# Masked attention with a residual norm: adjacency loaded by whole tiles, and three small buffers made one

## The diff under test

The adjacency comes in whole tiles of 128 x 2048 in a ring of three (24 KB a partition where five halves took 20 KB); GpSimd still makes masks by halves in a ring of eight. A load waits until both halves of the tile in its place are clamped. `x_even` and `xT` become views of `o_sb`, with new waits in GpSimd: the scaling of a group's rows waits for the store of the result that was there, and the norm for the product of a later group. The turning of the first three blocks of rows goes ahead in SyncE's order: behind tiles 6, 8 and 9 in place of 8, 9 and 10; all later ones stay behind tile C + 8.

```diff
-    P_RING, ROW_RING, ADJ_RING, X_RING = 3, 3, 5, 3
+    P_RING, ROW_RING, ADJ_RING, MASK_RING, X_RING = 3, 3, 3, 2 * TILES, 3
...
-        adj_sb = sb("adj_sb", [P, ADJ_RING, HALF], i32)
-        mask = sb("mask", [P, 2 * TILES, HALF], bf16)
+        adj_sb = sb("adj_sb", [P, ADJ_RING, COLS], i32)
+        mask = sb("mask", [P, MASK_RING, HALF], bf16)
...
-        x_even = sb("x_even", [P, TILES, D], f32)
-        xT = sb("xT", [P, TILES * P], f32)
...
         o_sb = sb("o_sb", [P, TILES, D], f32)
+        x_even, xT = o_sb, o_sb[:].rearrange("p t d -> p (t d)")
...
-            def load_adj(m):
-                if m >= ADJ_RING:
-                    sp.wait_ge(clamped, m - ADJ_RING + 1)
-                n, part = divmod(m, 2)
+            def load_adj(n):
+                if n >= ADJ_RING:
+                    sp.wait_ge(clamped, 2 * (n - ADJ_RING + 1))
...
-                load_adj(2 * n)
-                load_adj(2 * n + 1)
-                if n >= 8:
-                    turn_rows(n - 8)
+                load_adj(n)
+                for C in range(N_TILES - 8):
+                    if n == min((3 * C + 13) // 2, C + 8):
+                        turn_rows(C)
...
             def make_mask(m):
-                pool.wait_ge(adj_in[m % ADJ_RING], 16 * (m // ADJ_RING + 1))
-                wait(pool, s_used, m - 2 * TILES + 1)
+                n, part = divmod(m, 2)
+                if part == 0:
+                    pool.wait_ge(adj_in[n % ADJ_RING], 16 * (n // ADJ_RING + 1))
+                wait(pool, s_used, m - MASK_RING + 1)
...
             def even_rows(g):
...
-                    pool.wait_ge(turned, turn_of["x", g - 1] + 1)
+                    pool.wait_ge(turned, turn_of["q", g - 1] + 1)
+                    wait(pool, stored, 16 * (g - 2))
...
             def normalize(g):
                 pool.wait_ge(stats_ready, TILES * (g + 1))
                 wait(pool, stored, 16 * g)
+                pool.wait_ge(turned, turn_of["q", min(g + 2, GROUPS - 1)] + 1)
```

More of the change, by code:

```diff
@@ L224, in load_x @@
                 sp.dma_start(x_res[:, g % X_RING], of).then_inc(xres_in[g % X_RING], 16)
-            def load_adj(m):
-                if m >= ADJ_RING:
-                    sp.wait_ge(clamped, m - ADJ_RING + 1)
-                n, part = divmod(m, 2)
+            def load_adj(n):
+                if n >= ADJ_RING:
+                    sp.wait_ge(clamped, 2 * (n - ADJ_RING + 1))
                 U, i = divmod(n, TILES)
                 g, h = divmod(U, THIRDS)
-                at = h * COLS + part * HALF
-                sp.dma_start(adj_sb[:, m % ADJ_RING],
-                             adj[(g * TILES + i) * P:(g * TILES + i + 1) * P, at:at + HALF]).then_inc(adj_in[m % ADJ_RING], 16)
+                sp.dma_start(adj_sb[:, n % ADJ_RING],
+                             adj[(g * TILES + i) * P:(g * TILES + i + 1) * P, h * COLS:(h + 1) * COLS]
+                             ).then_inc(adj_in[n % ADJ_RING], 16)
             def turn_rows(C):
@@ L283, in make_mask @@
             def make_mask(m):
-                pool.wait_ge(adj_in[m % ADJ_RING], 16 * (m // ADJ_RING + 1))
-                wait(pool, s_used, m - 2 * TILES + 1)
-                half_mask = mask[:, m % (2 * TILES)]
-                nc.gpsimd.tensor_scalar(half_mask, adj_sb[:, m % ADJ_RING], 1.0, 0.0, ALU.min, ALU.max).then_inc(clamped, 1)
+                n, part = divmod(m, 2)
+                if part == 0:
+                    pool.wait_ge(adj_in[n % ADJ_RING], 16 * (n // ADJ_RING + 1))
+                wait(pool, s_used, m - MASK_RING + 1)
+                half_mask = mask[:, m % MASK_RING]
+                nc.gpsimd.tensor_scalar(half_mask, adj_sb[:, n % ADJ_RING, part * HALF:(part + 1) * HALF], 1.0, 0.0, ALU.min, ALU.max).then_inc(clamped, 1)
                 pool.wait_ge(clamped, m + 1)
@@ L368, in product_of_x @@
                     pe.wait_ge(w_in, 16)
-                nc.tensor.matmul(b[:], w_sb[:], xT[:], start=True, stop=True).then_inc(turned, 1)
+                nc.tensor.matmul(b[:], w_sb[:], xT, start=True, stop=True).then_inc(turned, 1)
             def turn_k(j):
@@ L473, in copy_xT @@
                     act.wait_ge(turned, turn_of["q", g - 1] + 1)
-                nc.scalar.copy(xT[:], bank("x", g)[:]).then_inc(xT_ready, 1)
+                nc.scalar.copy(xT, bank("x", g)[:]).then_inc(xT_ready, 1)
             def q_high(g):
@@ L620, in add_mask @@
                 cols = slice(part * 2 * CH, (part + 1) * 2 * CH)
-                nc.vector.tensor_tensor_reduce(out=scores[:, U % 2, i, cols], in0=S[pair % 2][:], in1=mask[:, pair % (2 * TILES)],
+                nc.vector.tensor_tensor_reduce(out=scores[:, U % 2, i, cols], in0=S[pair % 2][:], in1=mask[:, pair % MASK_RING],
                                                scale=1.0, scalar=before, op0=ALU.add, op1=ALU.max,
```

## What the kernel has to compute

```
scores = where(adj > 0, (x @ weight) @ input.T, -2**32 + 1)
atten  = softmax(scores / 0.07, axis=1)
y      = x + atten @ input
out    = (y - mean(y)) / sqrt(var(y) + 1e-5)      # by row
```

## Where the time went without the edit

| | before |
|---|---|
| median of 3 runs | 966.67 us (965.46 to 967.34) |
| the profiled execution: own time, span | 966.53 us, 964.7 us |
| PE busy | 924.5 us (96%) |
| DVE busy | 875.0 us (91%) |
| POOL busy | 709.8 us (74%) |
| ACT busy | 650.5 us (67%) |
| chain that ended last | PE 77%, DVE 13%, issue 7%, ACT 2%, DMA 0%, POOL 0% |
| adjacency loads | 288 of 512 KB, 5.0 us from issue to landing |
| turning of rows by DMA | 144, 6.9 us from issue to landing |

### Profiler output for the unedited kernel

How to read it: one execution, slowest core, us unless ns; L and a number is a source line. 1 busy time by engine, 2 the same in 40 slices (tenths; PEclk the granted TensorE clock), 3 DMA queues, 4 the chain that set the end, 5 groups by cost and what they waited for, 6 DMA issues and landing times.

```text
span 964.7 us, 15722 instructions
## 1 busy us (share of the span) xinstructions
PE 924.5 (96%) x4926; PEld 508.1 (53%) x4926; DVE 875.0 (91%) x1641; ACT 650.5 (67%) x827; POOL 709.8 (74%) x699
## 2 busy tenths in 40 slices
PE   2789999999999999999999999999999999999995
PEld 1345555555555555555555555555555555555553
DVE  6898899899899899999999999989989989989985
ACT  2676766667666776766776766777666766667772
POOL 2998676976877877877787787687697687787620
PEclk9989999999999999999999999999999999999998
DMA  9699999999999999999999999999999999999953
GB/s 296 195 231 252 264 264 265 237 251 260 237 257 269 242 272 251 253 260 269 258 257 258 259 271 247 253 258 271 268 238 252 268 246 273 264 239 260 201 95 66
DMA packets 360131, 237.03 MB, mean 246 GB/s; under 512 B 304624, under 2 KB 323184, under 8 KB 360048
## 3 DMA queue, kind: packets, MB, share of 16 engines
q1 hardware_dynamic: 360048, 236.03, 101.3%
HBM read 157.35 MB, written 3.15 MB: 166 GB/s over the span
## 4 chain that ended last, share of the span: by engine, by line
PE 77%; DVE 13%; issue 7%; ACT 2%; DMA 0%; DVEq 0%; POOL 0%; POOLq 0%; ACTq 0%; SPq 0%
PE O L429 11%; PE O L431 11%; PE O L430 11%; PE S L411 10%; PE S L413 10%; PE S L412 10%; PE T L388 10%; DVE scores L621 5%; DVE rows L656 3%; DVE acc L671 1%; PE T L395 1%; PE T L369 1%; ACT scores L489 1%; DVE v_low L595 1%; DVE x_res L699 1%
## 5 line engine op out<-in xcount | busy, mean ns | idle before, releaser
L287 POOL TENSOR_SCALAR mask<-adj_sb 128x1024 bf16<-128x1024 int32 x288 | 327.9, 1139 | 179.5 <-DVE rows L656 152.5
L489 ACT ACTIVATE scores<-scores,nbias,e_row 128x2048 f32<-128x2048 f32 x144 | 301.6, 2094 | 149.9 <-DVE nbias L631 149.9
L289 POOL TENSOR_SCALAR mask<-mask 128x1024 bf16<-128x1024 bf16 x288 | 314.5, 1092 | 23.9
L646 DVE SCALAR_TENSOR_TENSOR pT<-T,pT 128x512 f16<-128x512 f32 x288 | 197.6, 686 | 52.5 <-ACT pT L502 47.1
L411 PE MATMUL S<-kT,qT_high 128*128 128x512 f16 x576 | 220.4, 383 | 1.9 <-DVE half_peak L621 1.8
L412 PE MATMUL S<-kT,qT_high 128*128 128x512 f16 x576 | 220.1, 382 | 0.0
L413 PE MATMUL S<-kT,qT_low 128*128 128x512 f16 x576 | 219.8, 382 | 0.0
L429 PE MATMUL O<-pT,v_high 128*128 128x512 f16 x576 | 218.3, 379 | 0.9 <-DVE pT L646 0.6
L431 PE MATMUL O<-pT,v_low 128*128 128x512 f16 x576 | 218.3, 379 | 0.0
L430 PE MATMUL O<-pT,v_high 128*128 128x512 f16 x576 | 218.3, 379 | 0.0
L502 ACT ACTIVATE pT<-T 128x512 f16<-128x512 f32 x288 | 168.3, 584 | 58.9 <-PE T L388 58.9
(11 more groups left out here) (77 smaller groups left out, 587.9 us busy)
## 6 DMA issues: line engine op xcount, KB each, us to landing
adj_sb<-in_adj_dram SPq DMA_DIRECT2D x288, 512.0 KB, 5.0
x_res<-in_x_dram SPq DMA_DIRECT2D x12, 256.0 KB, 3.4
out_dram<-o_sb SPq DMA_DIRECT2D x11, 256.0 KB, 3.3
scores<-in_L_gnn_input_dram SPq DMA_DIRECT2D x3, 768.0 KB, 7.6
pT<-rows SPq DMA_TRANSPOSE x144, 6.9
scores<-in_L_gnn_input_dram SPq DMA_DIRECT2D x1, 512.0 KB, 8.2
scores<-in_L_gnn_input_dram SPq DMA_DIRECT2D x1, 256.0 KB, 6.5
out_dram<-o_sb SPq DMA_DIRECT2D x2, 128.0 KB, 1.8
```

Source lines behind the costliest of these rows:

```text
L287: nc.gpsimd.tensor_scalar(half_mask, adj_sb[:, m % ADJ_RING], 1.0, 0.0, ALU.min, ALU.max).then_inc(clamped, 1)
L289: nc.gpsimd.tensor_scalar(half_mask, half_mask, BIG, -BIG, ALU.mult, ALU.add).then_inc(mask_ready, 1)
L489: nc.scalar.activation(p, p, ACT.Exp, bias=nbias[:, U % 2, i:i + 1], scale=e_row[:, U // THIRDS % 2, i:i + 1], accum_out=sums[:, U % 3, i: ...
```

## A guess before measuring

TensorE was taken to bound the kernel, busy 399.08 of 400 us from 100 to 500 us, with VectorE the limit at the start; the terms summed to 0, giving 966.4 us, between 964.6 and 968.6.

## Timing with the edit

The kernel now needs 1.2% more time.

| | before | after |
|---|---|---|
| median | 966.65 us (965.46 to 967.34, 4 runs) | 978.16 us (977.66 to 978.56, 4 runs) |
| ratio, 95% interval | | 1.012 [1.0103, 1.0138] |
| span of the profiled execution | 964.7 us | 976.3 us |

The kernel became 11.5 us slower. The first part of the page after: busy time of each engine, its share of the span, instructions.

The account below looks back on a forecast made before the run.

Parts of the forecast that it names:

- the start: First 60 us, VectorE the limit: the only place that could give time back; up to 1 us either way.
- The first mask: GpSimd at the start: waits for a whole tile, perhaps 2 us more, absorbed since GpSimd idled 3.83 us before its third mask.
- the first rows were turned 6 us sooner: Start: rows turned some 6 us sooner gain nothing, as the first product was held only 0.6 us, by VectorE's split.
- a few microseconds once a group: GpSimd, later groups: how long the norm waits for a product of TensorE.
- so that is absorbed too: GpSimd's norm wait costs nothing, since GpSimd idles about 18 us a group and its masks run ahead.
- 0 on the path: Whole kernel: the change's effects sum to 0, with up to 1 us either way from mask shifts at the start.
- The range: Whole kernel's time: between 964.6 and 968.6 us.
- The strongest way to end slower: Tile load behind a waiting norm delays the rows' turning; TensorE stands 0.3 us in each of 12 groups: about 970 us.

## Looking back

### Why the prediction was wrong

The time was forecast at 966.4 us, no change; it is 978.16 us, 11.5 us slower.

What held: the start. The first mask came 1.1 us later and was absorbed, the first rows were turned 6 us sooner (45.40 for 51.42 us) and nothing came of it, and the waits of TensorE in the first 60 us are the same within 0.4 us. Whole-tile loads and the earlier turning are worth nothing: with the wait of the norm taken away and both kept, the kernel took 966.9 us. The size of the wait, "a few microseconds once a group", was right too: 2.7 us.

What failed is the step that followed: GpSimd idles about 18 us a group and its masks run ahead, "so that is absorbed too". The lateness was absorbed; no engine waits for a mask. But GpSimd was taken for an engine that matters only through what it delivers. **The main cause of the loss is the norm's new wait on GpSimd, by way of when GpSimd's instructions run: 2.7 us late, they fall on VectorE's, which hold GpSimd's up and are held by them, and VectorE, with little room, passes it on to TensorE.** The kernel before with this one wait added took 978.27 us, and VectorE was busy for 12.4 us more. With GpSimd's mask instructions replaced by ones that only write, the same wait cost 0.7 us (957.31 to 958.03 us) and VectorE was busy for 0.7 us more. The last link, from VectorE to TensorE, is seen in part: TensorE's wait for VectorE's addition of the mask grew from 1.8 to 8.4 us. So the forecast's sum, "0 on the path", left out what GpSimd's instructions do to the length of VectorE's.

How it goes: in the kernel before GpSimd mostly finishes two masks, waits for VectorE's split of the rows (87 times from 100 to 900 us) and starts behind its end, so that wait keeps the two apart; after the change it does so 65 times. Put 2.7 us late, GpSimd works back to back for several tiles to catch up and meets that split, the sums and the scales of the rows: a split took 2.07 us in place of 1.22, a scale of four columns 0.92 in place of 0.17. Splits of over 1.3 us are 36 in place of 26, and VectorE is busy for 888.3 us in place of 875.0. Each of nine groups loses 1.24 us, behind its second tile; then GpSimd is in step again. Which instructions meet depends on where the norm stands and not on an idle wait alone: with the norm one tile later, where it finds the product done, the kernel still took 973.57 us.

The range left no room for it. The strongest way to end slower was sought in late turning of rows (0.3 us a group). That way exists, but only at a longer delay: with the wait 4.5 us long the kernel took 987.39 us and TensorE waited 7.2 us for turned rows. At 2.7 us TensorE had no wait for turned rows.

It could have been read beforehand. In the trace of the kernel before, VectorE was busy for 372 of 400 us in the middle, so little room was left for longer instructions; and its split of the rows took 1.21 us at the shortest, 1.29 on average and 2.07 at the longest, for one shape, with an instruction of GpSimd running at the start of each long one.

### What to carry to other kernels

An engine with idle time can still cost time by when it runs, as GpSimd did here with a quarter of the span idle: before a wait is called absorbed, ask which instructions of a nearly full engine it moves it onto. Where one shape of an instruction shows two lengths, lay the timelines of the two engines side by side and find what the long ones overlap. A buffer shared to save room brings an order with it. Here three users of one buffer, which gave the 4 KB a partition for the whole tiles, cost 11.5 us; with the result in a buffer of its own, the other two sharing one, and small buffers of the start put into another, the same tiles fitted and the kernel took 966.9 us.

### What the runs showed of the hardware

GpSimd and VectorE held each other up for whole instructions, whichever started second: a split of 1.22 us took 2.07 us when it started 0.05 us behind a mask instruction of GpSimd, and GpSimd's next instruction, of 1.04 us, took 1.89 us (the one behind it started 1.98 us after it, where 1.12 is usual). Tiny instructions are held nearly as long: 0.92 us for a scale of four columns that takes 0.17. VectorE's additions of the mask, which read their scores from PSUM, kept to 1.275 us in either kernel. This agrees with the Trainium skill, page SBUF — State Buffer, section Who interferes with whom, by which the pair of ports that VectorE and GpSimd share is "an exclusive lock". By the same section an instruction of VectorE with two inputs in SBUF contends with one of GpSimd that reads SBUF and not with one that only writes it; here the splits took 1218 ns on average beside GpSimd instructions that only wrote, 1292 beside ones that read, and 1354 with the norm's wait beside ones that read. The scale of four columns reads a single tensor, so the rule of two inputs does not cover it; why it is held was not taken apart.
